# Moving GpSimd's bias addition for the next chunk from between its other residuals to ahead of the query residual

### What is the reference?

```python
def reference(x, Wqkv, bqkv, Wo, bo, w_gate, w_up, w_down):
    xn = (x - mean(x)) / sqrt(var(x) + 1e-5)
    q, k, v = split(xn @ Wqkv.T + bqkv)              # 16 heads of 16
    s = q @ k.T / 4                                  # j <= i and j >= i - 63
    attn = softmax(s) @ v @ Wo.T + bo
    g, u = xn @ (w_gate / 127).T, xn @ (w_up / 127).T
    ffn = (silu(g) * u) @ (w_down / 127).T
    return x + attn + ffn
```

### What does the change do?

GpSimd's addition of the bias rows to the next chunk's x stands ahead of the subtractions for the queries and keys of chunk c+2, not between the parts of the row maxima and the next hidden rest. Its waits and its operands are the same.

```diff
                 h_low(c, b, 4)
                 h_low(c, b, 5)
+                if not is_last(c):
+                    add_bo(c + 1, 1 - b)
                 if not is_last(c, 2):
                     qk_rest(c + 2, 0)
                     qk_rest(c + 2, 1)
                     qk_low(c + 2, 0)
                 if not is_last(c):
                     max_parts(TPC * c + 2, 0)
-                    add_bo(c + 1, 1 - b)
                     h_low(c + 1, 1 - b, 0)
                 if not is_last(c, 2):
                     qk_low(c + 2, 1)
```

### What did one profiled run look like?

How to read it: one execution, slowest core, us unless ns; L and a number is a source line. 1 busy time by engine, 2 the same in 40 slices (tenths; PEclk the granted TensorE clock), 3 DMA queues, 4 the chain that set the end, 5 groups by cost and what they waited for, 6 DMA issues and landing times.

```text
span 519.1 us, 16876 instructions
## 1 busy us (share of the span) xinstructions
PE 457.8 (88%) x6271; PEld 418.9 (81%) x6271; DVE 394.5 (76%) x1696; ACT 338.9 (65%) x743; POOL 251.2 (48%) x403
## 2 busy tenths in 40 slices
PE   3679799989999898999889898989989898999865
PEld 2669788979888887979788797979888797989755
DVE  2456859696988879797968879696978779798951
ACT  3555876766767686766647676766757676675640
POOL 3615454453647465454637455453647445354400
PEclk9977889999999999999989999999999899999987
DMA  8824105151422414151422405151332405141000
GB/s 235 260 70 129 23 10 151 44 159 44 116 86 65 117 41 142 44 158 45 135 60 61 128 23 158 45 158 44 111 91 67 116 22 160 43 139 45 2 21 24
DMA packets 49332, 46.64 MB, mean 90 GB/s; under 512 B 4840, under 2 KB 48876, under 8 KB 49244
## 3 DMA queue, kind: packets, MB, share of 16 engines
q1 hardware_dynamic: 49248, 45.52, 30.5%
HBM read 8.54 MB, written 4.19 MB: 25 GB/s over the span
## 4 chain that ended last, share of the span: by engine, by line
PE 43%; DVE 17%; SPq 9%; issue 9%; ACT 8%; POOL 7%; DMA 5%; POOLq 0%; ACTq 0%; DVEq 0%
PE ps_d L405 29%; SPq L352 5%; DVE raw_i L927 4%; SPq L348 4%; DMA q_aug<-q_parts 4%; DVE p_lo L934 4%; PE ps_s L510 4%; PE ps_t L526 3%; POOL x_bo L1086 3%; PE ps_t L530 3%; DVE tanh_g L940 2%; ACT qk_f L744 2%; POOL q_parts L1076 2%; DVE h_f L944 1%; ACT k_parts L744 1%
## 5 line engine op out<-in xcount | busy, mean ns | idle before, releaser
L405 PE MATMUL ps_d<-xT_hi,w_hi 128*128 128x256 f32 x512 | 144.6, 305 | 16.0 <-DVE h_f L944 6.4
L927 DVE CUSTOM_DVE_ANT_0 raw_i<-ps_s,mask_rows 128x128 bf16<-128x128 f32 x512 | 117.2, 284 | 25.3 <-PE ps_s L510 25.2
L405 PE MATMUL ps_d<-xT_lo,w_hi 128*128 128x256 f32 x512 | 134.4, 286 | 0.0
L767 ACT ACTIVATE raw_i<-ps_t 128x512 f32<-128x512 f32 x128 | 77.0, 602 | 78.0 <-PE ps_t L530 78.0
L405 PEld LDWEIGHTS ps_d<-xT_hi,w_hi 128*128 128x128 f32 x512 | 99.8, 195 | 22.0 <-DVE h_f L944 10.3
L934 DVE TENSOR_TENSOR p_lo<-raw_i,p_hi 128x512 bf16<-128x512 f32 x128 | 101.0, 789 | 7.0 <-ACT p_hi L773 6.8
L405 PEld LDWEIGHTS ps_d<-xT_lo,w_hi 128*128 128x128 f32 x512 | 99.9, 195 | 0.0
L1091 POOL TENSOR_TENSOR h_lo<-h_f,h_hi 128x256 fp32r<-128x256 f32 x96 | 78.0, 819 | 22.2 <-ACT h_hi L784 22.2
L773 ACT ACTIVATE p_hi<-raw_i 128x512 bf16<-128x512 f32 x128 | 80.8, 631 | 4.1
L526 PE MATMUL ps_t<-max_rows,mask_sel 112*128 112x128 bf16 x512 | 75.8, 223 | 0.1
L530 PE MATMUL ps_t<-q_aug,k_aug 97*128 97x64 bf16 x1024 | 75.2, 193 | 0.0
(11 more groups left out here) (114 smaller groups left out, 1117.0 us busy)
## 6 DMA issues: line engine op xcount, KB each, us to landing
k_aug<-k_parts SPq DMA_DIRECT2D x96, 160.0 KB, 2.8
q_aug<-q_parts SPq DMA_DIRECT2D x96, 128.0 KB, 2.7
x_in<-in_L_attn_x SPq DMA_DIRECT2D x16, 256.0 KB, 2.9
out_rows_dram<-out_rows SPq DMA_DIRECT2D x16, 256.0 KB, 2.2
v_win<-v_win SPq DMA_DIRECT2D x16, 136.0 KB, 2.5
v_win<-v_win SPq DMA_DIRECT2D x32, 68.0 KB, 2.1
raw_qkv<-in_L_attn_Wqkv SPq DMA_DIRECT2D x1, 768.0 KB, 6.3
raw_i<-in_L_ffn_w_gate SPq DMA_DIRECT2D x1, 768.0 KB, 9.2
```

The source lines that it names most:

```text
L405: mm = pe.matmul(dst, a, m, start=first and n == 0, stop=last and n == len(pairs) - 1, skip_group_check=True)
L767: act.activation(p_f[:, u % 2], ps_t[u % 2][:], ACT.Exp).then_inc(s_exp, 1)
L927: ins = dve.tensor_tensor_reduce(masked[:, u % 2, i], ps_s[u % 2][:, i * P:(i + 1) * P], mask_rows[:], -1.0, -2.0 * NEG, ALU.add, ALU.min, ...
```

### How fast was the old version?

| | |
|---|---|
| time, median of 3 runs | 519.31 us (514.08 to 523.63) |
| profiled execution, its own time | 520.93 us |
| its span | 519.1 us |
| mean granted TensorE clock | 0.964 |
| PE busy | 457.8 us (88%) |
| VectorE (DVE) busy | 394.5 us (76%) |
| ScalarE (ACT) busy | 338.9 us (65%) |
| GpSimd (POOL) busy | 251.2 us (48%) |

### What did the forecast say?

Steady chunks were taken as bound by a loop of waits through GpSimd's bias addition as much as by TensorE. 9.9 us idle and some 3 us clock, less VectorE's part, gave 519.3 - 11 = 508 us, 501 to 516.

### Faster or slower?

Faster: a run takes 3.6% less time than it did.

| | before | after |
|---|---|---|
| time, median | 518.49 us (514.08 to 523.63, 4 runs) | 498.30 us (498.02 to 499.08, 4 runs) |
| ratio to before | | 0.964 (95% interval 0.958 to 0.970) |
| span of the profiled execution | 519.1 us | 496.2 us |
| mean granted TensorE clock | 0.964 | 0.975 |
| PE busy | 457.8 us | 448.9 us |

The account below looks back on a forecast made before the run.

Parts of the forecast that it names:

- the term for VectorE: VectorE, 11.72 of 12 us busy ahead of TensorE's wait for the copies, will take back part of the gain; no size given.
- The change moves 1.7 us of GpSimd time into an idle stretch: In GpSimd's queue: the 1.72 us bias addition should run from 271.09 to 272.8, inside 5.60 us of idling until 273.53.
- The copies come 2.7 us earlier: On SyncE: query and key copies land 2.7 us earlier, then waiting for the key scores of the chunk's last group.
- The loop over the bias addition: Steady chunks: key eviction, GpSimd's bias addition (1.69 us), SyncE's load of x (0.38 us), ten copies, TensorE's query scores (1.85 us idle).
- The gain is what TensorE idles at the copies: On TensorE over 12 chunks: 5.6 + 4.3 = 9.9 us of idling saved, and some 3 us more from the granted clock.
- The rival: Late residual, addition in the query residual's slot every chunk, TensorE meets VectorE: about 521 us; no chance of its own given.

### Why was the prediction wrong?

The main cause of the gain is the one that was named. GpSimd's addition of the output bias to the next x stood between SyncE and the load of x, behind which the twelve query and key copies queue, and TensorE waited for the last query copy in eleven of the twelve steady chunks (those between the store of the first output and that of the thirteenth). With a third buffer for x, which frees SyncE from the addition and leaves GpSimd's order alone, the kernel took 505.0 us against 518.5 us of the kernel before beside it. That is 13.5 us of the roughly 20 us that the change brings (518.5 to 498.3 us). With the changed order kept, and SyncE's load of x held until 9.7 us behind the store of the output (10.2 us before the change), it took 513.0 us. What was wrong is the size: 508 us was predicted, between 501 and 516. The step that failed is the term for VectorE, 2 us taken off where the runs show some 5 us more gain.

- The change moves 1.7 us of GpSimd time into an idle stretch. Right: in the chunk looked at the addition starts 0.14 us behind the residual (VectorE's addition of the older x_bo to the output, which it waits for), and the query residual, GpSimd's next subtraction, finds it free 0.54 us before its data come.
- The copies come 2.7 us earlier, more than the longest wait on them. Right on average: the first copy is issued 7.9 us behind the residual and not 10.7 us, the last query copy 14.3 to 15.8 us behind the store of the output and not 17.1 to 18.3 us, and no wait for the copies is left.
- The loop over the bias addition was read from one chunk and taken for all. Right for seven of the twelve chunks before; in the other five, where TensorE waited at most 0.7 us for the copies, the chain that ended last runs over two operations of VectorE, p_lo (the low part of the exponentials) and v_f (the projected values). And the chain that the prediction showed, with the addition at 279.63, leads to the wait of 1.21 us at 292.71; the 1.85 us at 261.73 that were named with it are those of the chunk ahead.
- The gain is what TensorE idles at the copies, 9.9 us, and some 3 us of clock. Right as a size for this path, if a little low. Over the twelve chunks the kernel with the third buffer is 13.7 us shorter than before (338.3 against 352.0 us). TensorE idles 9.9 us less in them (17.0 against 26.9 us), and the same matmuls are busy 3.8 us less (321.3 against 325.1 us), 3.1 us of it in the two chunks of 31.6 and 31.0 us in which the granted clock fell behind the wait.
- VectorE "will take part back", for which some 2 us were taken off (9.9 + 3 against 11). This is the step that failed, and by its sign. With the third buffer alone all of the 9.9 us come. And the changed order gives some 5 us more, for which the sum had no term. I looked at when GpSimd's addition would run, not at what stood behind it. The addition had pushed GpSimd's third key part onto p_lo, which took 1.09 us instead of 0.73. The chain runs from it through VectorE's next operations to v_f and to TensorE, so the chunk pays: 28.19 us against 27.79 us without the overlap. That is 0.40 us times twelve, 4.8 us in all. With a second, unused addition in the old place and SyncE free the twelve chunks were 5.0 us longer than after the change, and the time was 506.0 us. With the addition moved so that it met that subtraction head on, the subtraction took 1.79 us and the chunk 28.9 us.
- The trace of before shows this cost as waits of TensorE, 4.3 us for v_f and 3.2 us for p_lo, which the prediction doesn't mention. While the copies bound the loop, these 0.40 us were probably hidden, as a VectorE that is 0.4 us late then only shortens TensorE's wait for the copies. No run holds SyncE as before and removes only the overlap. But the chunks of before at the full clock, 28.9 us on average with the first copy 10.7 us behind the store, lie between those of two kernels without the overlap, 28.7 us with it 10.2 us and 29.2 us with it 11.3 us behind.
- The times outside the twelve chunks were left out. They give 4.5 us of the 22.9 us by which the profiled span fell. The 3.4 us ahead of the chunks can't be put down to the change. TensorE waited only 0.2 us for copies there before the change and not at all after it. What differs is how long about 800 matmuls were busy, 74.8 and 71.4 us, at a granted clock of 0.87 to 0.90 and 0.89 to 0.92. And the kernel with both costs put back reached its first steady chunk at 92.7 us in a profiled execution of 528.7 us, against 92.2 us after the change and 95.6 us before it.
- The rival, that the addition would delay the query residual and the time would stay at 521 us, did not occur.

What stays open: why the opening differs, what the 1.1 us behind the chunks are, and how the fall of the clock depends on the waits.

The Trainium skill, in "SBUF — State Buffer", section "SBUF: two separate sides", says that VectorE and GpSimd share one port pair as an exclusive lock, held for a whole instruction, also for a VectorE operation with two SBUF inputs against a GpSimd one that reads SBUF. The traces agree: p_lo reads two SBUF operands, and before and after the change, with the third buffer, with the unused addition and with the addition moved onto it, it ended 0.54 or 0.55 us behind the end of the GpSimd operation it met.

### What carries over to other kernels?

An operation on an engine with idle time can still be the head of someone else's queue: follow its end through the in-order issuer (here SyncE, with a load first and twelve copies behind it) before calling the engine unimportant. When an operation is moved, ask also what moves up behind it, and which VectorE operations those meet on GpSimd. Read the chain in every chunk and not in one: here it ran over SyncE in seven of twelve and over VectorE in five. Two costs that end at the same wait need not add up: with the larger gone, the smaller (0.40 us a chunk here) is what is left to win.

### What did the runs show of the hardware?

- An overlap of a GpSimd subtraction or addition with VectorE's subtraction p_lo (128x512) made whichever came second wait. p_lo took 0.69 us alone, 1.08 to 1.09 us against k_parts, and 1.79 us against an x_bo that had started 0.03 us earlier. The other way round x_bo took 1.72 us when p_lo had begun 0.1 us before it, and 1.28 us when it had started first.
- In the steady chunks TensorE's granted clock fell behind some of its waits for the copies, although the waits were short. In the kernel before eleven of the twelve chunks have one, of 0.4 to 1.9 us; the 5 us behind the one of 1.85 us and behind one of 1.21 us had a mean granted clock of 0.66, while another of 1.21 us had 1.00 behind it. With the longer hold on SyncE (until GpSimd has made the third part of the keys) the waits were 1.3 to 2.7 us, and nine of twelve were followed by 0.50 or 0.66, where 0.50 is 1.2 of the 2.4 GHz. At the full clock that kernel's chunks took 29.2 us; at that length the twelve would have taken some 351 us and took 376 us. Of these 25 us, 19 are matmuls that were busy longer (340.3 us against twelve times 26.76); the rest is longer waits. After the change, and with the third buffer, none of the twelve chunks lost any.
- The spread went with these waits: 514 to 524 us before, 498.0 to 499.1 us after. That the one makes the other is argued from the chunks, not tested.
